# Routing of an eight-expert layer in wide operations, with tiles that gather their rows by index

### Which function is being tuned?

```python
# first layer, experts: E = 8, H = 256, two experts for each token
scores = xf @ Wg                                  # 8192 x 8
topk_scores, topk_idx = jax.lax.top_k(scores, 2)
topk_probs = jax.nn.softmax(topk_scores, axis=-1)
combine = zeros.at[arange(n)[:, None], topk_idx].set(topk_probs)
h = silu(einsum('nc,ech->enh', xf, W1))
eo = einsum('enh,ehc->enc', h, W2)
y = einsum('ne,enc->nc', combine, eo)             # added to the residual stream
```

### What does the change do?

The eight-expert routing no longer writes rows to expert lists. It stores normalized rows in token order, computes scores of all tokens into one PSUM bank, picks experts and computes list positions in operations over all 64 row tiles, and builds the list of token numbers by position with one-hot matrices on TensorE. The tile loop gathers its rows by that list with four indirect DMAs a tile on GpSimd. The tile result is stored unweighted, and GpSimd multiplies gathered results by their weights in stage three. The four-expert layer keeps its way.

```diff
 # stage three, GpSimd
+            def weigh(t, b):
+                if not live(t):
+                    return
+                pool.wait_ge(gathered[b], (t - b) * 16 * GR + 32 * GR)
+                both = got[:, b, :, :].rearrange("p i (r c) -> p i r c", c=C)
+                nc.gpsimd.tensor_tensor(both, both, k.weight[:, :, group(t)].unsqueeze(3).broadcast_to([P, 2, GR, C]),
+                                        ALU.mult).then_inc(weighed.sem, 1)
             def step(s, b):
+                gather(s, b)
+                if isinstance(s, int) and s == 0:
+                    weigh(s, b)
+                elif not isinstance(s, int) or s >= 2:
+                    weigh(s - 1, 1 - b)
 # stage three, VectorE, ahead of the addition
-                dve.wait_ge(gathered[b], (t - b) * 16 * GR + 32 * GR)
+                dve.wait_ge(weighed.sem, weighed.at(t))
 # routing: route() becomes sort_rows(); TensorE
+            for t in range(NG):
+                turn(t)          # four transposes
+                if t >= 1:
+                    score(t - 1) # four products into one bank of 64 x 8 scores
+            score(NG - 1)
+            nc.tensor.matmul(bank_c[:, :], ones[:, :], both[:, :], start=True, stop=True).then_inc(ranked, 1)
+            nc.tensor.matmul(bank_r[:, :], before[:, :], both[:, :], start=True, stop=True).then_inc(ranked, 1)
+            for b in range(NB):                     # NB = 16, UNITS = 4, HI = 156
+                for i in range(2):
+                    for u in range(UNITS):
+                        nc.tensor.matmul(bank_l[:, 0:HI], by_part[:, b % 2, i, u, :], hot_hi[:, b % 2, i, u, :], ...)
+                        last = nc.tensor.matmul(bank_l[:, 0:HI], by_tile[:, b % 2, i, u, :], hot_hi[:, b % 2, i, u, :], ...)
+                last.then_inc(spread, 1)
 # routing, ScalarE
+            for b in range(NB):
+                nc.scalar.activation(by_part[:, b % 2, :, :, :], hot_lo[:, b % 2, :, :, :], ACT.Copy, scale=part[:, 0:1])
+                for u in range(UNITS):
+                    last = nc.scalar.activation(by_tile[:, b % 2, :, u, :], hot_lo[:, b % 2, :, u, :], ACT.Copy,
+                                                scale=float(P * (b * UNITS + u)))
 # routing, VectorE
+            find(by_row(bank_s[:, :]), 0)           # five operations, 512 elements a partition
+            link(v.scalar_tensor_tensor(rest[:, :, :], pick[:, 0, :, :], -3e38, by_row(bank_s[:, :]), ALU.mult, ALU.add))
+            find(rest[:, :, :], 1)
...
+            link(v.tensor_tensor_scan(passed..., carry..., counts..., 0.0, ALU.mult, ALU.add))
...
+            def one_hot(b):
+                for out, table, size, value in ((hot_lo, lo_table, P, lo_bf), (hot_hi, hi_table, HI, hi_bf)):
+                    shape = [P, 2, UNITS, size]
+                    v.tensor_tensor(out[:, b % 2, :, :, :], table[:, :].unsqueeze(1).unsqueeze(1).broadcast_to(shape),
+                                    value[:, :, js].unsqueeze(3).broadcast_to(shape), ALU.is_equal).then_inc(hot, 1)
+            v.tensor_copy(moe.token[:, :], bank_l[:, 0:HI])
 # routing, GpSimd
-                for i in range(top):
-                    for r in range(GR):
-                        pool.indirect_dma_start(moe.dram_rows[:, :],
-                                                bass.IndirectOffsetOnAxis(ap=index[q][:, i, r:r + 1], axis=0),
-                                                row[:, q, i, r, :], None).then_inc(sent[q], 16)
 # tile loop: the direct row load of SyncE is left out where not gated; GpSimd
+            def gather(t, q):
+                b = q % 2
+                ...                                 # waits: gather t-2 landed, tile t-4 turned
+                nc.gpsimd.tensor_copy(token[b][:, :], moe.token[:, group(t)]).then_inc(indexed.sem, 1)
+                pool.wait_ge(indexed.sem, indexed.at(t))
+                for r in range(GR):
+                    pool.indirect_dma_start(rows[:, q, r, :], None, moe.dram_rows[:, :],
+                                            bass.IndirectOffsetOnAxis(ap=token[b][:, r:r + 1], axis=0)
+                                            ).then_inc(rows_loaded[q], 16)
 # tile loop, VectorE
-                if moe.extra == 1:
-                    last = nc.vector.tensor_tensor(y[:, q, :, :], bank, rows[:, q, :, C:C + 1].broadcast_to([P, GR, C]),
-                                                   ALU.mult)
+                if not gated:
+                    last = nc.vector.tensor_copy(y[:, q, :, :], bank)
```

More of the change, by code:

```diff
@@ L1063, in _, with gather @@
             indexed.start(pool)
-            def step(s, b):
-                if not isinstance(s, int) or s >= 2:
-                    pool.wait_ge(gathered[b], (s - b) * 16 * GR)
+            weighed.start(pool)
+            def weigh(t, b):
+                if not live(t):
+                    return
+                pool.wait_ge(gathered[b], (t - b) * 16 * GR + 32 * GR)
+                pool.sem_inc(begun, 1)
+                both = got[:, b, :, :].rearrange("p i (r c) -> p i r c", c=C)
+                nc.gpsimd.tensor_tensor(both, both, k.weight[:, :, group(t)].unsqueeze(3).broadcast_to([P, 2, GR, C]),
+                                        ALU.mult).then_inc(weighed.sem, 1)
+            def step(s, b):
+                gather(s, b)
[3 more added lines that the diff above has]
+                    weigh(s - 1, 1 - b)
+            def gather(s, b):
+                if not live(s):
+                    return
                 pool.sem_inc(begun, 1)
@@ L1783, in __init__ @@
         self.spare = self.NT - self.fill
-        self.rows = E * self.CAP + self.spare * GT
+        self.rows = E * self.CAP + self.spare * GT if top == 1 else TOK
         self.dst_rows = top * TOK + (E + self.spare) * GT if top == 1 else self.NT * GT
@@ L1789, in fresh, with plan @@
     if kind == "B":
-        return Moe(8, 2, 2, False, False, 1)
+        return Moe(8, 2, 2, False, False, 0)
     return Moe(4, 1, 4, True, True, C)
-def plan(m, k, moe, split=False):
+def plan(m, moe):
     nc = m.nc
@@ L1870, in fill_ends @@
         sp.wait_ge(written, 16 * (E + moe.spare))
[L1872 to L1880, removed]
-    nc = m.nc
[L1889 to L1895, removed]
-    prefer = sb("prefer", [P, E])
[L1897 to L1919, removed]
@@ new lines, in plan, with sort_rows @@
+    return tables, work_out, fill_spare, fill_ends
+def sort_rows(m, k, moe):
+    nc = m.nc
+    E, NT = moe.E, moe.NT
+    HI = NT * GR
+    STEPS = RT // GR
+    UNITS = 4
+    NB = RT // UNITS
+    sb = lambda n, shape, dt=F32: m.sb(f"sort_{n}", shape, dt)
+    row, xT = sb("row", [P, 4, GR, C]), sb("xT", [P, 2, GT])
+    before, ones = sb("before", [P, P], BF16), sb("ones", [P, P], BF16)
+    prefer = sb("prefer", [P, E])
+    lo_table, hi_table, part = sb("lo_table", [P, P], BF16), sb("hi_table", [P, HI], BF16), sb("part", [P, 1])
+    carry = sb("carry", [P, E, RT])
+    steps_512, tile_no = sb("steps_512", [P, STEPS]), sb("tile_no", [1, NT])
+    w, rest, pick = sb("w", [P, RT, E]), sb("rest", [P, RT, E]), sb("pick", [P, 2, RT, E])
+    both = sb("both", [P, RT * E], BF16)
+    best, narrow, apart = sb("best", [P, 2, RT]), sb("narrow", [P, RT]), sb("apart", [P, 3, RT])
+    counts, passed = sb("counts", [P, E, RT]), sb("passed", [P, E, RT])
+    slots, slots2, slots3 = (sb(f"slots{i}", [P, RT, E]) for i in range(3))
+    over = sb("over", [P, E, STEPS])
+    n, first, first_row = sb("n", [P, E]), sb("first", [P, E + 1]), sb("first_row", [P, E])
+    ge, te = sb("ge", [1, NT, E]), sb("te", [1, NT])
+    picked, pos = sb("picked", [P, 2, RT, E]), sb("pos", [P, 2, RT])
+    hi_raw, hi_up, hi = (sb(f"hi{i}", [P, 2, RT]) for i in range(3))
+    lo_bf, hi_bf = sb("lo_bf", [P, 2, RT], BF16), sb("hi_bf", [P, 2, RT], BF16)
+    hot_lo, hot_hi = sb("hot_lo", [P, 2, 2, UNITS, P], BF16), sb("hot_hi", [P, 2, 2, UNITS, HI], BF16)
+    by_part, by_tile = sb("by_part", [P, 2, 2, UNITS, P], BF16), sb("by_tile", [P, 2, 2, UNITS, P], BF16)
+    bank_t, bank_s, bank_r, bank_c, bank_l = k.bank[0:2], k.bank[2], k.bank[3], k.bank[4], k.bank[5]
+    zeroed, made = m.sem("sort_zeroed"), m.sem("sort_made")
+    normed, stored = m.sem("sort_normed"), [m.sem(f"sort_stored{q}") for q in range(4)]
+    turned, copied, scored = m.sem("sort_turned"), m.sem("sort_copied"), m.sem("sort_scored")
+    steps, summed, powered, ranked = m.sem("sort_steps"), m.sem("sort_summed"), m.sem("sort_powered"), m.sem("sort_ranked")
+    parted, hot, valued, spread = m.sem("sort_parted"), m.sem("sort_hot"), m.sem("sort_valued"), m.sem("sort_spread")
@@ L1927, in _ @@
             nc.gpsimd.memset(before[:, :], 1.0).then_inc(zeroed, 1)
+            nc.gpsimd.memset(carry[:, :, :], 1.0).then_inc(zeroed, 1)
             nc.gpsimd.memset(ones[:, :], 1.0).then_inc(made, 1)
+            nc.gpsimd.memset(first[:, :], 0.0).then_inc(made, 1)
             iota(prefer[:, :], [[-1, E]], E)
[L1930 to L1933, removed]
@@ L1934, in _ @@
```

(171 more changed lines are left out.)

144 lines of the change are left out of this document (20 added, 124 removed).

### What does the profiler show before the change?

How to read it: one execution, slowest core, us unless ns; L and a number is a source line. 1 busy time by engine, 2 the same in 40 slices (tenths; PEclk the granted TensorE clock), 3 DMA queues, 4 the chain that set the end, 5 groups by cost and what they waited for, 6 DMA issues and landing times. The chain is left out here.

```text
span 1590.4 us, 32168 instructions
## 1 busy us (share of the span) xinstructions
PE 1165.7 (73%) x9322; PEld 898.5 (56%) x9338; DVE 1019.8 (64%) x3092; ACT 745.4 (47%) x1699; POOL 599.8 (38%) x593
## 2 busy tenths in 40 slices
PE   2995333149995279989985289898989885199995
PEld 2884322138884157766773146555555554188885
DVE  5676655625552367889976268888888875266652
ACT  3662111025553167677762246666656654144441
POOL 2775677710000673444000412243434344124443
PEclk9997555569998579999997689999999996599998
DMA  5111311547775221121000210111111111555550
GB/s 142 40 40 24 66 54 52 98 104 199 199 199 133 58 62 41 42 51 45 15 7 1 60 13 12 15 36 25 35 24 35 25 35 40 159 161 168 161 160 26
DMA packets 154047, 113.78 MB, mean 72 GB/s; under 512 B 31539, under 2 KB 143798, under 8 KB 153974
## 3 DMA queue, kind: packets, MB, share of 16 engines
q1 hardware_dynamic: 140278, 82.57, 21.2%
q0 software_dynamic: 13696, 30.34, 6.3%
HBM read 68.83 MB, written 39.82 MB: 68 GB/s over the span
## 5 line engine op out<-in xcount | busy, mean ns | idle before, releaser
L1075 POOL DMA_INDIRECT c_got<-results_b,c_index x128 | 123.2, 962 | 110.8 <-DVE c_norm_stats L576 69.1
L2234 PE MATMUL bank<-tile_down,tile_hidden 128*128 128x128 f32 x1232 | 162.1, 275 | 0.0
L2234 PEld LDWEIGHTS bank<-tile_down,tile_hidden 128*128 128x128 f32 x1232 | 157.1, 192 | 8.0
L1635 ACT ACTIVATE d_prob<-d_prob 128x512 f32<-128x512 f32 x128 | 80.1, 626 | 151.5 <-DVE d_prob L1353 151.2
L1951 POOL DMA_INDIRECT rows_b<-route_row,route_index x128 | 123.2, 962 | 50.1 <-issue 49.5
L2368 POOL DMA_INDIRECT out_dram<-tile_y,tile_index x76 | 80.7, 1062 | 135.5 <-DVE tile_y L2337 118.1
L1504 PEld LDWEIGHTS bank<-ident,d_prob 128*128 128x128 f32 x512 | 54.5, 142 | 105.5 <-ACT d_prob L1635 64.7
L2220 PE MATMUL bank<-tile_x_rest,tile_w_high 128*128 128x512 f32 x230 | 105.1, 457 | 4.8 <-ACT tile_w_high L2259 4.0
L1504 PE MATMUL bank<-ident,d_prob 128*128 128x128 f32 x512 | 83.9, 287 | 25.8 <-ACT d_probT L1642 25.3
L2347 DVE TENSOR_TENSOR tile_hidden<-tile_silu,bank 128x512 f32<-128x512 f32 x76 | 52.3, 688 | 75.2 <-ACT tile_silu L2284 75.2
L2284 ACT ACTIVATE tile_silu<-bank 128x512 f32<-128x512 f32 x76 | 45.4, 598 | 105.7 <-PE bank L2222 105.7
(11 more groups left out here) (312 smaller groups left out, 3130.4 us busy)
## 6 DMA issues: line engine op xcount, KB each, us to landing
tile_rows<-rows_b SPq DMA_DIRECT2D x39, 260.0 KB, 3.1
results_b<-tile_y SPq DMA_DIRECT2D x39, 256.0 KB, 3.3
tile_rows<-rows_e SPq DMA_DIRECT2D x19, 514.0 KB, 4.0
tile_up<-L_ffn_expert_wv_dram SPq DMA_DIRECT2D x19, 512.0 KB, 3.4
tile_up<-L_ffn_W_dram SPq DMA_DIRECT2D x39, 128.0 KB, 2.5
tile_down<-L_ffn_W_dram SPq DMA_DIRECT2D x39, 128.0 KB, 2.4
tile_down<-L_ffn_expert_proj_dram SPq DMA_DIRECT2D x19, 256.0 KB, 2.8
x_rows<-x_dram SPq DMA_DIRECT2D x8, 512.0 KB, 7.2
```

The costliest lines, as they stand in the source:

```text
L1075: pool.indirect_dma_start(tiles(got[:, b, i, :], r), None, dram["results_b"][:, :], bass.IndirectOffsetOnAxis(ap=index[b][:, i, r:r + 1], ...
L2234: last = nc.tensor.matmul(tiles(bank_y[b], r), tiles(hidden[:, b, j, :], r), down_w[:, q, j, :], start=j == 0 and r == 0, stop=j == NK - 1 ...
```

### What were the times without the change?

| | |
|---|---|
| median of 3 runs | 1592.39 us (1591.19 to 1597.15) |
| profiled execution: time, span | 1592.1 us, 1590.4 us |
| mean granted clock of TensorE | 0.865 of full speed |
| busy: TensorE, VectorE, ScalarE, GpSimd | 1165.7, 1019.8, 745.4, 599.8 us |
| routing: first to last scatter starts | 165.9 to 326.8 us |
| first weight load of the first-layer tiles | 334.1 us |
| first index copy of stage three | 517.6 us |
| first and last result gather of stage three | 519.0 to 753.8 us |

### What was expected?

The prediction took GpSimd to bound the old routing and TensorE the old tile loop, which would become bound by GpSimd's gathers. Routing -80, tile loop +67 and stage three +6 gave -7 us, 1585 us, range 1558 to 1612.

### What happened to the run time?

New time over old: 1.0256, so slower.

The kernel with the change takes 1636.70 us (median of 4 runs, 1626.19 to 1642.26), against 1593.63 us of the kernel before in the same comparison: 1.0256 times as long, 95% interval 1.0229 to 1.0283. The profiled execution took 1626.19 us (span 1624.5 us, granted clock 0.879); it is the shortest of the four, so the stages of this one execution account for some 10 us less than the medians.

The account below looks back on a forecast made before the run.

Parts of the forecast that it names:

- 80 us from routing in wide operations: Routing: removing all 128 scatters leaves about 104 us of routing, so tiles start 80 us earlier.
- 67 us lost in the tile loop: First-layer tile loop: 39 tiles take 234 us plus about 17 us, against 184 us, so 67 us lost.
- 6 us lost in stage three: Stage three: the added GpSimd multiply costs 3 us at the start and 3 us of friction.
- transposes and scores: Routing: sixteen groups of transposes and score products take about 32 us.
- choice and positions: Routing: some 25 wide VectorE operations at 0.68 us each, with short ones about 25 us.
- one-hot products to the list: Routing: 16 batches of one-hot products on VectorE at 2.7 us each, 43 us, with 3 us of tail.
- Pace of the tile loop: Tile loop: four gathers and an index copy take 5.8 us on GpSimd, which becomes the bound; 6.0 with VectorE slowing.
- about 17 us of filling and draining: Tile loop: time added to the 234 us of 39 tiles for filling and draining, about 17 us.
- The tile loop before as bound by TensorE: Old first-layer tile loop: TensorE bounds it, 142 us busy in 170, about 4.35 us a tile.
- a ring of about 15 us: Stage three: gathers (10.0 us), multiply (about 3 us) and addition form a ring just under the present group time.
- the present group time of 15.7 us: Stage three before the change: time of one group, 15.7 us, taken as just above the new ring.
- The forecast's strongest rival: Tile-loop gathers at 6.4 us and a binding stage-three ring, 15 us more each, 1615 us; slower overall had 0.24.

### Why was the prediction wrong?

The forecast was 1585 us, a gain of 7 us that was the small rest of three terms: 80 us from routing in wide operations, 67 us lost in the tile loop, 6 us lost in stage three. The kernel got slower, by 43 us in the medians and 34 us in the profiled execution.

**Main cause.** The change takes 128 indirect DMAs out of the routing and puts 156 into a loop that had other work to do, at 1.25 us each on GpSimd plus 0.8 us for the index copy: 5.87 us a tile where the loop took 3.99, or 71 us over 38 tiles. Between the first weight load and stage three the loss is 79.1 us, more than the 72.4 us that the routing gained. With the gathers left out and rows loaded by one direct DMA from fixed places, the kernel took 1537.3 us, 97 us less than with them (that loop, at 170.7 us, is also 14 us shorter than the one before the change). On top of that the weighting on GpSimd costs 25 us in stage three: without it the kernel took 1603.0 us and the stage was back at its old length, 405.5 us against 404.7. Together the two outweigh the routing's gain.

**Routing, -80 us forecast, -72.4 measured.** The mechanism was right. The parts: transposes and scores 41 us where 32 were counted, choice and positions 22 (25 counted), one-hot products to the list 51 (46 counted with the tail). Most of the miss is in the first: TensorE was busy for 38.1 of 39 us at the lower clock level (0.50 in the row for 147 to 186 us), and a group took 2.45 us where 2.0 were counted. VectorE's operations on 512 elements a partition took 0.69 us, as counted. The one-hot tables took 1.22 and 1.45 us, 2.7 us a batch as forecast, but the forecast's reason for it doesn't hold: at 0.68 us for 512 elements, 2,272 elements are 3.0 us. That this term came out is luck.

**Pace of the tile loop, 6.0 us a tile forecast, 5.87 measured.** Right: four gathers and a copy set it. TensorE had slack, as said. The Trainium skill, DMA: Bandwidth & Descriptors, section Anatomy of one DMA, calls descriptor generation "small, variable" beside a fixed cost of about 2 us a DMA, most of it completion. Here a gather landed 2.9 us (median) after its issue, and the next ones were issued meanwhile, so this does not set the pace. What sets it is the 1.25 us from one indirect DMA of 128 rows to the next on GpSimd; the trace doesn't say which part of it is descriptor generation. The measurement decides.

**Length of the tile stretch, +67 us forecast, +79.1 measured: the first failed step.** The forecast added "about 17 us of filling and draining" to 39 tiles and compared with 184 us. The pace came out 6 us better than that, 228 us to the end of the last gather instead of 234. The term of 17 us, for which the forecast had no row, measured 36, from the end of the last gather to the first result gather of stage three: it is mis-sized by 19 us. Those 184 us, to stage three's start, already held 18 us of stage change (last result store at 499.5 us, first index copy at 517.6), and so must the new sum. From the end of the last gather to that copy it is 34.6 us: 8 until the gather has landed, 9 of computing, and 17.4 of stage change. Part of the late landing has a cause of its own: the last three tiles are all padding, and their unfilled places all name row 0. With those places spread over different rows the last tile's transposes started 2.6 us after the last gather's start instead of 9.2, and the stretch from last gather to stage three fell by 6.4 us; whether the whole kernel gains by it (1626.4 us, against 1634.7 and 1636.7) is not clear of the scatter.

**The tile loop before as bound by TensorE.** Also too simple. With direct loads from four fixed places TensorE ran without a gap at 3.64 us a tile; the old loop took 3.99 (4.35 in the forecast, which divided the window from 350 to 520 us, with the stage change in it, by 39). In the steady part it is 3.62 against 3.84, and the 0.2 us between them are waits of TensorE for rows, 6.0 us in 31 tiles before and 0.5 with direct loads. Holding the row buffer until the tile was finished, as the old kernel did, changed little (1540.5 us against 1537.3), so why the rows came late in the old loop is open.

**Stage three, +6 us forecast, +24.4 measured: the second failed step, and the larger one.** The forecast put a ring of about 15 us (gathers 10.0, multiply about 3, addition) against "the present group time of 15.7 us" and found room. The ring was sized well: 15.0 to 16.2 us. But 15.7 us was a mean over two regimes, and a little high: from the first gather of the first group to that of the last (519.0 to 744.9 us) it is 15.1 us a group, no room at all. For the first six groups, while the pipeline behind fills, GpSimd's gathers alone set 10.8 to 11.3 us; later the other engines set about 18 us, and there GpSimd waits and the multiply is free. The ring costs nothing in the second regime and 4 to 5 us a group in the first. Without the multiply the first groups came every 10.8 us again. With the multiply kept on GpSimd but its result thrown away and the addition not waiting for it, they came every 12.8 to 13.4 us and the stage took 415.6 us: 14 us are the ring, and the other 11 us fit GpSimd's own time. The multiply itself is short, 1.91 us. By the Trainium skill, GPSIMD Engine Reference, section Performance versus the Vector engine, a `tensor_tensor` takes about 2.6 cycles an element, by which 1,024 elements would be an estimated 2.2 us; the trace has less. More than half of what the multiply costs (14 of 25 us) came from where it stands.

**The rest.** In six profiled executions that keep the multiply, the unchanged part behind stage three took 669.6 to 676.0 us, against 666.7 before and 667.6 without the weighting, each in one execution. These are 3 to 9 us that none of the runs explains; executions of the kernel before differ by 11 us among themselves (1586.6 to 1597.5). Part of the difference between the profiled 34 us and the 43 us of the medians may lie here. It stays open.

The sum as measured: -72.4 + 79.1 + 24.4 + 3.0 = +34.1 us. The forecast's strongest rival had gathers at 6.4 us a tile and a ring that has become the bound, 15 us more each, at 1615 us. Its second half came true, with 18 us. Its first half did not: the pace was 5.87 us, and the 12 us more in that stretch came from its end. The forecast gave slower too little, because its two losses were priced without the end of the one stage and the start of the other.

### What carries over to other kernels?

Moving irregular access from one stage to another doesn't remove it: count the indirect DMAs before and after (128 and 156 here), and ask beside which work the new ones stand. A mean group time is no budget for a new link in a ring: read the group times one by one, for the start of a pipeline often runs at another limit than its middle. When a stage is replaced in a sum, let old and new term begin and end at the same two events, the change to the next stage included, and fill unused places of an index list with different rows (6 us at the end of the loop here).

### What did the runs show of the hardware?

- An indirect DMA of 128 rows held GpSimd for 0.95 us with 0.30 us between two, in the first layer's stages, as a scatter of 520-byte rows before the change and as a gather of 512-byte rows after it.
- Gathers whose descriptors all read one row of HBM are slow: from 470 to 500 us, some 480 packets and 0.98 MB took 56.9% of the DMA engines' time with unfilled places naming row 0, and 11.9% with them spread; the late gathers landed 4.1 to 8.6 us after issue.
- TensorE's granted clock stayed at the lower level, 1.2 GHz, through 39 us in which it was busy for 38.1, with transposes of 128 columns and score products of 8 columns.
